# A two-layer graph kernel on one core: the arithmetic of the layer-norm factors moves from GpSimd to VectorE, and GpSimd keeps the power

## The chip, the core and the metric

The kernel runs on one core of a Trainium2 chip. A core has five engines with queues of their own: TensorE (PE, matrix multiply; PEld is its weight load), VectorE (DVE), ScalarE (ACT), GpSimd (POOL) and SyncE (SP, which here only issues the loads). They meet through semaphores. The metric is the device time of one execution in microseconds (us); lower is better. A difference of 0.2% (about 4.6 us here) is about what a measurement of this kernel can tell from no change.

## The reference

There are 8192 rows of 128 features and one 8192 x 8192 matrix `adj`. Everything is float32.

```
# layer 0
xw    = x @ weight
Vxw   = adj @ xw
scale = sum(d_list * filt * d_list, axis=0)
x     = layernorm(x + adj @ (scale[:, None] * Vxw) + bias)
# layer 1
msg   = adj.T @ x
x     = layernorm(x + msg / adj.sum(axis=0)[:, None])      # a degree of zero gives 0
```

So the matrix meets the features three times, and between those times stands a row-wise layer norm: mean and variance over the 128 features of each row, then (v - mean) / sqrt(var + 1e-5).

## The kernel before

**Tiles and phases.** The 8192 columns are cut into 8 chunks of 1024. A block is one 1024 x 1024 piece of the matrix, loaded as 8 units of 128 x 1024 (512 KB each). Phase 1 computes adj @ xw, phase 2 adj @ (scale * Vxw), phase 3 adj.T @ x. In phase 1 the block also serves the part of phase 2 that is ready (a "dual" block), so phase 2 itself has only the remaining blocks: 8 or fewer per chunk, falling by one from chunk to chunk. In phase 3 each of the 8 chunks has 8 blocks.

**One unit.** A float32 unit is split in two parts so that TensorE can multiply it at its fast format: ScalarE copies it to `hi` (L376, L380), VectorE subtracts, `lo = raw - hi` (L456), and TensorE issues hi x w_hi, hi x w_lo and lo x w_hi, six matmuls of 512 columns (L567). The features of a block are split likewise, by halves, into `w_hi` (ScalarE, L362) and `w_lo` (VectorE, L444). The buffers are `raw` (8 units, in phase 3 another 8 in `partial`), `hi` (8 units) and `lo` (4 units). So VectorE can be at most four units ahead of TensorE, and ScalarE at most eight.

**The order of work.** Nothing is scheduled by a tool: every engine walks the same list of blocks (`walk`), and at given units a hook runs the work that a finished chunk needs. `epilogue` of an engine says what stands at which quarter (two units) of which of the next blocks. For a finished chunk, ScalarE copies the sums out of PSUM (`copy_out`), TensorE turns them (`transpose`), VectorE adds them up (`add_up`, in phase 3 also `add_residual`) and computes BN_STATS in two halves (`first_half`, `last_half`, L521), GpSimd makes the norm factors of the chunk's 8 x 128 rows (`norm_factors`, L319 to L334, ten operations on 128 x 8 numbers), and ScalarE applies them (`norm_rows`, L401: eight activations with `scale=rstd` and `bias=shift`, in two halves of four). I call the sixteen times that this happens norm steps 0 to 15: steps 0 to 7 for the chunks of layer 0, 8 to 15 for those of layer 1.

**Where the hooks stand.** In steps 0 to 5 the last BN_STATS of a chunk stand after unit 3 of one block, and ScalarE's first norm half stands after unit 1 of the next block. In step 6 all of VectorE's part stands after unit 7 of a block and ScalarE's first half after unit 3 of the next. In step 7 the last BN_STATS stand after unit 5, and in steps 8 to 14 after unit 3; ScalarE's first half again stands after unit 1 of the next block. Step 15 has no matrix work behind it. ScalarE waits at L398 for `norm_ready`, with all later `hi` and `w_hi` in the queue behind that wait.

## Time and profile before

| what | value |
|---|---|
| time, median of 3 runs | 2300.74 us (2300.37 to 2301.49) |
| span of the profiled execution | 2298.1 us, so 2.6 us lie around the span if that execution took the median time |
| PE, DVE, ACT, POOL busy | 2193.1 (95%), 1834.1 (80%), 1617.9 (70%), 173.6 us (8%) |
| mean granted TensorE clock | 0.978 of full speed |

The profile shows one execution. The span is the time from its first to its last instruction; the runs' own times, which hold a little more, are those of the first line. Busy shares are means over the three phases: phase 1 lasts until about 1205 us, phase 2 until about 1545 us, phase 3 until about 2245 us in its full blocks, and the rest is the last chunk's tail. The norm steps lie in the last three stretches alone.

### The profile page before, as it was taken

The numbers are of one execution on the slowest core, as the hardware profiler recorded it, in microseconds if no ns is written. First come the engines' busy times: TensorE is split into PE (matmuls) and PEld (weight loads), VectorE is DVE, ScalarE is ACT, GpSimd is POOL, SyncE is SP. The second block draws the span as 40 slices with busy tenths as digits, with TensorE's granted clock in tenths as the row PEclk, the third lists the DMA queues.
The fourth block names the chain that finished last, engine by engine and source line by source line (L and its number), as shares of the span: only waits on it lengthen the run. The fifth ranks groups of instructions, "written<-read, shape, count | busy, mean of one in ns | idle before, by whom it ended". The sixth has DMA issues, their size and how long they took to land.

```text
span 2298.1 us, 34465 instructions
## 1 busy us (share of the span) xinstructions
PE 2193.1 (95%) x9678; PEld 1801.4 (78%) x9678; DVE 1834.1 (80%) x1819; ACT 1617.9 (70%) x2329; POOL 173.6 (8%) x178
## 2 busy tenths in 40 slices
PE   8999999999999999999998999879999999999996
PEld 7888888888888888888886877658787777778775
DVE  6888696877666656687797988779898898989986
ACT  7888685766555545575686887767787687777875
POOL 0000000000000000000003112220202102021020
PEclk9999999999999999999998999899999999999998
DMA  9999797877776767688897998889998999999993
GB/s 342 341 343 340 257 352 244 295 269 264 232 256 202 252 192 221 215 306 279 277 375 259 384 342 320 283 302 391 331 390 320 373 360 327 372 337 379 362 327 134
DMA packets 199102, 697.99 MB, mean 304 GB/s; under 512 B 21441, under 2 KB 30017, under 8 KB 198977
## 3 DMA queue, kind: packets, MB, share of 16 engines
q1 hardware_dynamic: 197392, 692.21, 84.9%
q0 software_dynamic: 1152, 4.19, 0.5%
q8 instruction: 44, 0.72, 0.1%
q14 instruction: 82, 0.66, 0.1%
q10 hardware_dynamic: 432, 0.20, 0.0%
HBM read 692.32 MB, written 4.19 MB: 303 GB/s over the span
## 4 chain that ended last, share of the span: by engine, by line
issue 89%; POOL 7%; DMA 2%; ACT 1%; POOLq 0%; ACTq 0%
POOL var L319 5%; DMA out<-rows 2%; POOL half_rstd L329 1%; ACT rows L401 1%; ACT hi L380 0%; POOL mean L331 0%; POOL var L326 0%; POOL spread L323 0%; POOL var L324 0%; POOL spread L321 0%; POOL mean L320 0%; POOL rstd L332 0%; POOL shift L334 0%; ACT features L401 0%; ACTq L370 0%
## 5 line engine op out<-in xcount | busy, mean ns | idle before, releaser
L456 DVE TENSOR_TENSOR lo<-raw,hi 128x1024 fp32r<-128x1024 f32 x1064 | 1261.4, 1222 | 339.6 <-PE side L567 263.1
L567 PE MATMUL main<-hi,w_hi 128*128 128x512 f32 x2512 | 796.2, 399 | 71.0 <-ACT hi L380 63.0
L567 PE MATMUL main<-lo,w_hi 128*128 128x512 f32 x2512 | 786.8, 395 | 0.0
L567 PE MATMUL main<-hi,w_lo 128*128 128x512 f32 x2512 | 786.1, 395 | 0.0
L567 PEld LDWEIGHTS main<-hi,w_hi 128*128 128x128 f32 x2512 | 474.7, 191 | 180.1 <-ACT hi L380 73.0
L362 ACT ACTIVATE w_hi<-features 128x512 fp32r<-128x512 f32 (+3 forms) x328 | 230.5, 703 | 501.8 <-PE side L567 336.4
L567 PEld LDWEIGHTS main<-lo,w_hi 128*128 128x128 f32 x2512 | 477.0, 191 | 106.6 <-DVE lo L456 7.1
L380 ACT ACTIVATE hi<-raw 128x1024 fp32r<-128x1024 f32 x552 | 548.8, 1046 | 16.6 <-DMA raw<-AT 8.9
L567 PEld LDWEIGHTS main<-hi,w_lo 128*128 128x128 f32 x2512 | 479.6, 191 | 101.8
L376 ACT ACTIVATE hi<-raw 128x1024 fp32r<-128x1024 f32 x512 | 533.7, 1047 | 0.9 <-DMA raw<-AT 0.7
L456 DVE TENSOR_TENSOR lo<-partial,hi 128x1024 fp32r<-128x1024 f32 x248 | 288.7, 1222 | 45.7 <-ACT hi L380 44.9
L444 DVE TENSOR_TENSOR w_lo<-features,w_hi 128x512 fp32r<-128x512 f32 (+1 forms) x328 | 255.1, 778 | 49.3 <-ACT w_hi L362 38.5
L319 POOL TENSOR_TENSOR var<-stats 128x8 f32<-128x8 f32 x16 | 114.2, 7140 | 2067.7 <-DVE stats L521 2067.7
L380 ACT ACTIVATE hi<-partial 128x1024 fp32r<-128x1024 f32 x248 | 245.4, 1044 | 0.0
L567 PE MATMUL side<-hi,w_hi 128*128 128x512 f32 x560 | 172.7, 390 | 0.0
L567 PE MATMUL side<-hi,w_lo 128*128 128x512 f32 x560 | 172.6, 390 | 0.0
L567 PE MATMUL side<-lo,w_hi 128*128 128x512 f32 x560 | 172.5, 390 | 0.0
L567 PEld LDWEIGHTS side<-hi,w_lo 128*128 128x128 f32 x560 | 105.1, 188 | 21.8
L567 PEld LDWEIGHTS side<-lo,w_hi 128*128 128x128 f32 x560 | 105.1, 188 | 21.8
L567 PEld LDWEIGHTS side<-hi,w_hi 128*128 128x128 f32 x560 | 105.1, 188 | 21.8
L376 ACT ACTIVATION_READ_ACCUMULATOR hi<-raw (+1 forms) x512 | 95.2, 186 | 0.0
L401 ACT ACTIVATE features<-rows,shift,rstd 128x128 f32<-128x128 f32 x64 | 26.2, 480 | 68.6 <-POOL shift L334 68.6
(58 smaller groups left out, 342.1 us busy)
## 6 DMA issues: line engine op xcount, KB each, us to landing
raw<-AT SPq DMA_DIRECT2D x800, 512.0 KB, 4.9
raw<-A SPq DMA_DIRECT2D x264, 512.0 KB, 5.5
partial<-A SPq DMA_DIRECT2D x248, 512.0 KB, 5.5
partial<-x SPq DMA_DIRECT2D x8, 512.0 KB, 7.0
out<-rows POOLq DMA_DIRECT2D x8, 512.0 KB, 5.6
d_sb<-d ACTq DMA_DIRECT2D x1, 96.0 KB, 2.4
filt_sb<-filt ACTq DMA_DIRECT2D x1, 96.0 KB, 4.5
w_sb<-weight SPq DMA_DIRECT2D x1, 64.0 KB, 2.2
```

Source lines behind the costliest of these rows:

```text
L319: pool.tensor_tensor(var4[:, :], even[:, :, 2], odd[:, :, 2], ALU.add)
L329: pool.tensor_tensor(half_rstd[:, :], var4[:, :], minus_half[:, :], ALU.pow).then_inc(factor_step, 1)
L362: act.activation(w_hi[:, half, ops, :], features[:, ops, bass.ds(J * CHUNK + half * HB, HB)], ACT.Copy).then_inc(w_hi_ready, 1)
L376: done = act.activation(hi[:, u, part], slots[which][:, u, part], ACT.Copy, accum_out=deg_parts[:, I, at])
L380: act.activation(hi[:, u, :], slots[which][:, u, :], ACT.Copy).then_inc(hi_ready, 1)
L401: done = act.activation(to, rows[:, t, :], ACT.Identity, bias=shift[:, t:t + 1], scale=rstd[:, t:t + 1])
L444: dve.tensor_tensor(w_lo[:, half, ops, :], features[:, ops, bass.ds(J * CHUNK + half * HB, HB)], w_hi[:, half, ops, :].bitcast(F32), ALU.s ...
L456: dve.tensor_tensor(lo[:, u % LO_RING, :], slots[which][:, u, :], hi[:, u, :].bitcast(F32), ALU.subtract).then_inc(lo_ready, 1)
L567: done = pe.matmul(into[n][:, b, :], weights[2 * w + op][k], tile[:, k * CHUNK + b * BANK:k * CHUNK + (b + 1) * BANK], start=start and k = ...
```

## The change

Nine of the ten small operations of `norm_factors` move to VectorE; GpSimd keeps the power, var4 ** -0.5. VectorE's new `variance` (six operations) stands directly behind the last BN_STATS of a chunk, and its new `factors` (three operations, behind a wait on the power) stands at a hook of its own: one quarter later in steps 0 to 5 and 7, two quarters later in steps 8 to 14, directly behind `variance` in steps 6 and 15. There are two new semaphores, `var_ready` and `half_rstd_ready`. No load or store, and no hook of another engine, moves.

```
--- before.py
+++ after.py
@@ -137,6 +137,8 @@
         residual_added = sem("residual_added")
         stats_ready = sem("stats_ready")
         factor_step = sem("factor_step")
+        var_ready = sem("var_ready")
+        half_rstd_ready = sem("half_rstd_ready")
         norm_ready = sem("norm_ready")
         scaled = sem("scaled")
         normed = sem("normed")
@@ -311,27 +313,8 @@
 
             def norm_factors(chunks):
 
-
-
-                even, odd = stats[:, :, 0:3], stats[:, :, 3:6]
-                step = 5 * chunks
-                pool.wait_ge(stats_ready, 2 * chunks + 2)
-                pool.tensor_tensor(var4[:, :], even[:, :, 2], odd[:, :, 2], ALU.add)
-                pool.tensor_tensor(mean2[:, :], even[:, :, 1], odd[:, :, 1], ALU.add)
-                pool.tensor_tensor(spread[:, :], even[:, :, 1], odd[:, :, 1], ALU.subtract).then_inc(factor_step, 1)
-                pool.wait_ge(factor_step, step + 1)
-                pool.tensor_tensor(spread[:, :], spread[:, :], spread[:, :], ALU.mult)
-                pool.tensor_scalar(var4[:, :], var4[:, :], 4.0 / P, 4.0 * EPS, ALU.mult, ALU.add).then_inc(factor_step, 1)
-                pool.wait_ge(factor_step, step + 2)
-                pool.tensor_tensor(var4[:, :], var4[:, :], spread[:, :], ALU.add).then_inc(factor_step, 1)
-
-                pool.wait_ge(factor_step, step + 3)
-                pool.tensor_tensor(half_rstd[:, :], var4[:, :], minus_half[:, :], ALU.pow).then_inc(factor_step, 1)
-                pool.wait_ge(factor_step, step + 4)
-                pool.tensor_tensor(mean2[:, :], mean2[:, :], half_rstd[:, :], ALU.mult)
-                pool.tensor_tensor(rstd[:, :], half_rstd[:, :], half_rstd[:, :], ALU.add).then_inc(factor_step, 1)
-                pool.wait_ge(factor_step, step + 5)
-                pool.tensor_tensor(shift[:, :], zero_col[:, 0:TILES], mean2[:, :], ALU.subtract).then_inc(norm_ready, 1)
+                pool.wait_ge(var_ready, chunks + 1)
+                pool.tensor_tensor(half_rstd[:, :], var4[:, :], minus_half[:, :], ALU.pow).then_inc(half_rstd_ready, 1)
 
             with pool.Fori(0, NC) as c:
                 norm_factors(c)
@@ -521,17 +504,42 @@
                         done = dve.bn_stats(stats[:, t, :], rows[:, t, :])
                     done.then_inc(stats_ready, 1)
 
+                rows_before = m - NC
+
+                def variance():
+                    even, odd = stats[:, :, 0:3], stats[:, :, 3:6]
+                    dve.wait_ge(stats_ready, 2 * rows_before + 2)
+                    dve.wait_ge(normed, 2 * rows_before) if not is_first(rows_before) else None
+                    dve.tensor_tensor(var4[:, :], even[:, :, 2], odd[:, :, 2], ALU.add)
+                    dve.tensor_tensor(mean2[:, :], even[:, :, 1], odd[:, :, 1], ALU.add)
+                    dve.tensor_tensor(spread[:, :], even[:, :, 1], odd[:, :, 1],
+                                      ALU.subtract).then_inc(factor_step, 1)
+                    dve.wait_ge(factor_step, 3 * rows_before + 1)
+                    dve.tensor_tensor(spread[:, :], spread[:, :], spread[:, :], ALU.mult)
+                    dve.tensor_scalar(var4[:, :], var4[:, :], 4.0 / P, 4.0 * EPS, ALU.mult,
+                                      ALU.add).then_inc(factor_step, 1)
+                    dve.wait_ge(factor_step, 3 * rows_before + 2)
+                    dve.tensor_tensor(var4[:, :], var4[:, :], spread[:, :], ALU.add).then_inc(var_ready, 1)
+
+                def factors():
+                    dve.wait_ge(half_rstd_ready, rows_before + 1)
+                    dve.tensor_tensor(rstd[:, :], half_rstd[:, :], half_rstd[:, :], ALU.add)
+                    dve.tensor_tensor(mean2[:, :], mean2[:, :], half_rstd[:, :], ALU.mult).then_inc(factor_step, 1)
+                    dve.wait_ge(factor_step, 3 * rows_before + 3)
+                    dve.tensor_tensor(shift[:, :], zero_col[:, 0:TILES], mean2[:, :],
+                                      ALU.subtract).then_inc(norm_ready, 1)
+
                 first_half = lambda: statistics(range(TILES // 2))
-                last_half = lambda: statistics(range(TILES // 2, TILES))
+                last_half = lambda: (statistics(range(TILES // 2, TILES)), variance())
                 if kind == 1:
                     return {3: keep_rows}, {}, {}, {}
                 if kind == 3:
-                    return {3: add_up}, {1: add_residual, 3: first_half}, {1: last_half}, {}
+                    return {3: add_up}, {1: add_residual, 3: first_half}, {1: last_half, 3: factors}, {}
                 if chunk == NC - 2:
-                    return {3: lambda: (add_up(), first_half(), last_half())}, {}, {}, {}
+                    return {3: lambda: (add_up(), first_half(), last_half(), factors())}, {}, {}, {}
                 if chunk == NC - 1:
-                    return {}, {0: add_up, 1: first_half, 2: last_half}, {3: invert_degrees}, {}
-                return {3: add_up}, {0: first_half, 1: last_half}, {}, {}
+                    return {}, {0: add_up, 1: first_half, 2: last_half, 3: factors}, {3: invert_degrees}, {}
+                return {3: add_up}, {0: first_half, 1: last_half, 2: factors}, {}, {}
 
 
             dve.memset(side[0][:, :, :], 0.0).then_inc(side_zeroed, 1)
```

The instructions of VectorE in phase 2, step 2, before the change. The rows stand behind the first two `lo` of the block; each row is a line, an operation, what it writes from what, and what it waits for.

```order
L456 TENSOR_TENSOR lo<-raw,hi 128x1024 [waits unit_done,hi_ready] x2
L521 BN_STATS stats<-rows 128x6 [waits released]
L521 BN_STATS stats<-rows 128x6 x3
L444 TENSOR_TENSOR w_lo<-features,w_hi 128x512 [waits w_hi_ready]
L456 TENSOR_TENSOR lo<-raw,hi 128x1024 [waits unit_done,hi_ready] x4
L444 TENSOR_TENSOR w_lo<-features,w_hi 128x512 [waits w_hi_ready]
L456 TENSOR_TENSOR lo<-raw,hi 128x1024 [waits unit_done,hi_ready] x4
L444 TENSOR_TENSOR w_lo<-features,w_hi 128x512 [waits w_hi_ready]
L456 TENSOR_TENSOR lo<-raw,hi 128x1024 [waits unit_done,hi_ready] x4
```

The same place after the change, from the third operation of `variance` on. The `lo` of L456 is now L439, `w_lo` of L444 is now L427, BN_STATS of L521 is now L504.

```order
L515 TENSOR_TENSOR spread<-stats 128x8
L518 TENSOR_TENSOR spread<-spread 128x8 [waits factor_step]
L519 TENSOR_SCALAR var<-var 128x8
L522 TENSOR_TENSOR var<-var,spread 128x8 [waits factor_step]
L427 TENSOR_TENSOR w_lo<-features,w_hi 128x512 [waits w_hi_ready]
L439 TENSOR_TENSOR lo<-raw,hi 128x1024 [waits unit_done,hi_ready] x2
L526 TENSOR_TENSOR rstd<-half_rstd 128x8 [waits half_rstd_ready]
L527 TENSOR_TENSOR mean<-mean,half_rstd 128x8
L529 TENSOR_TENSOR shift<-zero_col,mean 128x8 [waits factor_step]
L439 TENSOR_TENSOR lo<-raw,hi 128x1024 [waits unit_done,hi_ready] x2
L427 TENSOR_TENSOR w_lo<-features,w_hi 128x512 [waits w_hi_ready]
L439 TENSOR_TENSOR lo<-raw,hi 128x1024 [waits unit_done,hi_ready] x4
```

Between the fourth and the sixth `lo` of the block's second half there is now a place where VectorE waits for GpSimd; six small operations stand ahead of the next `w_lo`, and two `lo` stand between them and the wait.

VectorE in phase 3, the last of the steps 8 to 14, before the change, from the last BN_STATS on.

```order
L521 BN_STATS stats<-rows 128x6 [waits residual_added]
L521 BN_STATS stats<-rows 128x6 x3
L444 TENSOR_TENSOR w_lo<-features,w_hi 128x512 [waits w_hi_ready]
L456 TENSOR_TENSOR lo<-raw,hi 128x1024 [waits unit_done,hi_ready] x4
L444 TENSOR_TENSOR w_lo<-features,w_hi 128x512 [waits w_hi_ready]
L456 TENSOR_TENSOR lo<-partial,hi 128x1024 [waits unit_done,hi_ready] x4
L444 TENSOR_TENSOR w_lo<-features,w_hi 128x512 [waits w_hi_ready]
L456 TENSOR_TENSOR lo<-partial,hi 128x1024 [waits unit_done,hi_ready] x4
```

The same place after the change.

```order
L513 TENSOR_TENSOR var<-stats 128x8 [waits normed,stats_ready]
L514 TENSOR_TENSOR mean<-stats 128x8
L515 TENSOR_TENSOR spread<-stats 128x8
L518 TENSOR_TENSOR spread<-spread 128x8 [waits factor_step]
L519 TENSOR_SCALAR var<-var 128x8
L522 TENSOR_TENSOR var<-var,spread 128x8 [waits factor_step]
L427 TENSOR_TENSOR w_lo<-features,w_hi 128x512 [waits w_hi_ready]
L439 TENSOR_TENSOR lo<-raw,hi 128x1024 [waits unit_done,hi_ready] x4
L526 TENSOR_TENSOR rstd<-half_rstd 128x8 [waits half_rstd_ready]
L527 TENSOR_TENSOR mean<-mean,half_rstd 128x8
L529 TENSOR_TENSOR shift<-zero_col,mean 128x8 [waits factor_step]
L427 TENSOR_TENSOR w_lo<-features,w_hi 128x512 [waits w_hi_ready]
```

Here `w_lo` and four `lo` stand between `variance` and the wait, and the next block's `w_lo` stands behind it.

GpSimd in the first of its two loops (steps 0 to 7) before the change, from the first operation to the power.

```order
L336 ISA
L319 ISA
L319 TENSOR_TENSOR var<-stats 128x8 [waits stats_ready]
L320 TENSOR_TENSOR mean<-stats 128x8
L321 TENSOR_TENSOR spread<-stats 128x8
L322 ISA
L323 TENSOR_TENSOR spread<-spread 128x8 [waits factor_step]
L324 TENSOR_SCALAR var<-var 128x8
L325 REGISTER_ALU
L326 TENSOR_TENSOR var<-var,spread 128x8 [waits factor_step]
L328 REGISTER_ALU
L329 TENSOR_TENSOR half_rstd<-var,minus_half 128x8 [waits factor_step]
```

The same loop after the change.

```order
L319 ISA
L317 ISA
L317 TENSOR_TENSOR half_rstd<-var,minus_half 128x8 [waits var_ready]
L319 REGISTER_ALU
L319 COMPARE_AND_BRANCH
```

The power is now the only operation of a turn, and waits for VectorE's `var_ready`.

## Rows read from the trace of the kernel before

**Rows 1.** The page's first lines: span, and busy time of each engine.
```profile
span 2298.1 us, 34465 instructions
...
PE 2193.1 (95%) x9678; PEld 1801.4 (78%) x9678; DVE 1834.1 (80%) x1819; ACT 1617.9 (70%) x2329; POOL 173.6 (8%) x178
```

**Rows 2.** Waits, 1205 to 1545 us: who waited for whom, us in total, times, longest.
```profile
ACT features L401 <- POOL shift L334: 68.6, 8, 9.3
DVE lo L456 <- ACT hi L380: 44.2, 7, 6.4
DVE w_lo L444 <- ACT w_hi L362: 19.6, 9, 6.8
```

**Rows 3.** Waits, 1545 to 2245 us.
```profile
ACT rows L401 <- POOL shift L334: 59.2, 7, 9.4
DVE lo L456 <- ACT hi L380: 44.9, 7, 6.4
PE main L567 <- ACT hi L380: 31.0, 7, 5.0
DVE w_lo L444 <- ACT w_hi L362: 10.6, 7, 1.6
DVE w_lo L444 <- issue: 9.4, 2, 4.8
DVE lo L456 <- PE main L567: 0.6, 3, 0.2
```

**Rows 4.** GpSimd in order of time, step 9: start, us, operation, [idle before].
```profile
1727.15 7.98 POOL L319 TENSOR_TENSOR var<-stats 128x8 f32<-128x8 f32 x1 [76.07 <-DVE stats L521]
...
1736.37 1.66 POOL L329 TENSOR_TENSOR half_rstd<-var,minus_half 128x8 f32<-128x8 f32 x1
1738.11 0.20 POOL L331 TENSOR_TENSOR mean<-mean,half_rstd 128x8 f32<-128x8 f32 x1
```

**Rows 5.** VectorE in order of time, step 9.
```profile
1726.97 0.68 DVE L444 TENSOR_TENSOR w_lo<-features,w_hi 128x512 fp32r<-128x512 f32 x1
1727.57 4.63 DVE L456 TENSOR_TENSOR lo<-raw,hi 128x1024 fp32r<-128x1024 f32 x4
1732.11 0.69 DVE L444 TENSOR_TENSOR w_lo<-features,w_hi 128x512 fp32r<-128x512 f32 x1
1732.71 2.36 DVE L456 TENSOR_TENSOR lo<-partial,hi 128x1024 fp32r<-128x1024 f32 x2
1741.49 2.36 DVE L456 TENSOR_TENSOR lo<-partial,hi 128x1024 fp32r<-128x1024 f32 x2 [6.42 <-ACT hi L380]
1745.36 0.69 DVE L444 TENSOR_TENSOR w_lo<-features,w_hi 128x512 fp32r<-128x512 f32 x1 [1.50 <-ACT w_hi L362]
```

**Rows 6.** ScalarE in order of time, steps 9, 6 and 15.
```profile
1738.78 1.65 ACT L401 ACTIVATE rows<-rows,shift,rstd 128x128 f32<-128x128 f32 x4 [8.09 <-POOL shift L334]
...
1505.09 1.65 ACT L401 ACTIVATE features<-rows,shift,rstd 128x128 f32<-128x128 f32 x4 [8.78 <-POOL shift L334]
...
2289.18 3.18 ACT L401 ACTIVATE rows<-rows,shift,rstd 128x128 f32<-128x128 f32 x8 [9.28 <-POOL shift L334]
```

**Rows 7.** GpSimd and VectorE in order of time, steps 6 and 15.
```profile
1496.34 5.12 POOL L319 TENSOR_TENSOR var<-stats 128x8 f32<-128x8 f32 x1 [14.76 <-DVE stats L521]
...
1496.76 4.62 DVE L456 TENSOR_TENSOR lo<-raw,hi 128x1024 fp32r<-128x1024 f32 x4
...
2285.34 0.20 POOL L319 TENSOR_TENSOR var<-stats 128x8 f32<-128x8 f32 x1 [57.34 <-DVE stats L521]
```

**Rows 8.** VectorE's small dependent operations near 1547 us, in order of time.
```profile
1547.54 0.22 DVE L466 SCALAR_TENSOR_TENSOR abs_deg<-inv_deg 128x64 f32<-128x64 f32 x1
1547.80 0.20 DVE L469 TENSOR_SCALAR no_inv<-abs_deg 128x64 uint32<-128x64 f32 x1
```

**Rows 9.** Stretches: busy us per engine, then granted clock, DMA share, GB/s.
```profile
1224.60:1230.00 5.40, 5.34 (x12) 3.85 (x12) 3.77 (x4) 5.40 (x10) 0.00 (x0) 0.50 0.55 182
1551.00:1554.50 3.50, 3.50 (x10) 2.75 (x10) 3.50 (x4) 2.65 (x3) 0.00 (x0) 0.52 1.01 380
```

## The prediction

> **What bounds the kernel now.** I read the page first. TensorE is busy for 95% of the span, VectorE for 80%, GpSimd for 8% [rows 1], so by shares alone a change to GpSimd's work should be worth nothing. The waits by stretch say otherwise. In phase 2 and in the full blocks of phase 3 ScalarE stands still for 68.6 and 59.2 us, eight and seven times, until GpSimd's `shift` is there [rows 2, 3]. Behind that wait stand `hi` and `w_hi`, so VectorE then waits for ScalarE: 44.2 + 19.6 us and 44.9 + 10.6 us. VectorE's other waits there are 9.4 us that no engine causes and 0.6 us for TensorE [rows 3]. So from 1205 us on VectorE has no slack towards TensorE: what it loses at a norm step is not caught up, and the distance from one step to the next is VectorE's work plus its waits. I therefore count in VectorE's time.
>
> Next I looked at one step in order of time, to see why GpSimd is late. In step 9 the operation `var` takes 7.98 us [rows 4], although the same operation takes 0.20 us in step 15 [rows 7]. While it stands there, VectorE runs `w_lo` and `lo` without a gap from 1726.97 to 1732.71 + 2.36 = 1735.07 [rows 5], and `var` ends at 1727.15 + 7.98 = 1735.13, 0.06 us later. In step 6 the run of VectorE is shorter and ends at 1501.38; `var` takes 5.12 us and ends at 1501.46 [rows 7]. In step 15 VectorE has nothing behind its statistics. So `var` waits until VectorE stops, and VectorE stops only when it has no `hi`, because ScalarE is already waiting for the factors: a ring of three engines, which breaks when the buffers are dry. Then `var` and the other nine run, ScalarE starts its activations at 1738.78 [rows 6], VectorE gets its first `hi` at 1741.49 after 6.42 us, and after a second wait of 1.50 us the second half of `w_lo` runs at 1745.36 [rows 5]. That is 7.9 us of VectorE per step. Seven steps of phase 2 have this pattern (44.2 us in seven waits); step 6 has another, told below.
>
> **The change part by part.** *The power stays on GpSimd and also reads SBUF*, so I take it to be held off by VectorE's run as `var` was. But VectorE now waits for it at `factors`, which ends the run early, wherever that hook stands. That is the gain.
>
> *The nine operations on VectorE.* The trace has none of 128 x 8. The nearest are 128 x 64, which follow each other, dependent, at 1547.54 and 1547.80 [rows 8]: 0.26 us from start to start, an upper bound, 2.3 us for nine. The lower bound is nothing. Five of the nine have to wait for a result of this engine, and the others can follow without a gap; 56 columns less and four without a gap let me estimate 0.8 us for `variance` and 0.35 us for `factors`, 1.15 us per step.
>
> *The wait at `factors`.* The power takes 1.66 us, and its follower starts 0.08 us after it (1736.37 + 1.66 to 1738.11 [rows 4]). With a hand-over at each end I take 1.9 us. It is bounded by 0 (the power runs while VectorE works, and is done at the hook) and by what `var` lost in step 9, 7.78 us more than the power itself. I take 1.9 because both ends of `var` in rows 4 and 7 lie at the end of VectorE's run. Queued behind this wait are all later `lo` and `w_lo`, so TensorE runs dry for a moment in each step.
>
> *What is late next.* From ScalarE's first activation (1738.78) to the `w_lo` of the second half (1745.36) ScalarE needs 6.6 us [rows 5, 6]; this chain stays. In steps 8 to 14 VectorE has only `w_lo` and four `lo` between `factors` and that `w_lo`, 0.60 + 4.54 = 5.1 us by the starts 1726.97, 1727.57 and 1732.11 [rows 5], so it waits another 1.5 us. In steps 0 to 5 the hook stands after two `lo` instead of four, two more stand behind it (2.3 us), 7.4 us in all, and this wait is gone. Step 7 has `w_lo` and four `lo` behind its hook as steps 8 to 14 have.
>
> So VectorE's time per step falls by:
> - steps 0 to 5: 7.9 - 1.15 - 1.9 = 4.85 us, six times: 29.1
> - steps 7 and 8 to 14: 7.9 - 1.15 - 1.9 - 1.5 = 3.35 us, eight times: 26.8
> - step 6: ScalarE's chain sets its end. Its activations start at 1505.09 [rows 6]; `var` could start at 1496.34 [rows 7]. After the change they follow `variance`, a power that nothing holds off (VectorE waits at once) and `factors`: 0.8 + 0.1 + 1.66 + 0.1 + 0.45 = 3.1 us, so about 1499.4: 5.7
> - step 15: GpSimd's ten take 2289.18 - 2285.34 = 3.84 us [rows 6, 7]; the same 3.1 us, less 0.1 for the start, replace them: 0.8
>
> The sum is 62.4 us. The first 1205 us don't change, and the loads, which deliver 380 GB/s where they are asked for it [rows 9], get shorter pauses and no more bytes. Span 2298.1 - 62.4 = 2235.7; with the 2.6 us around it 2238.3 us. The profiled execution's own time is not among the runs shown, so I set it to their median.
>
> *A check from TensorE's side.* It stops for 31.0 us, seven times, in phase 3 [rows 3], and after such a stop its granted clock is 0.50, the lower level of 1.2 GHz, for some 5 us [rows 9]. After the change `w_lo` of the next block comes about 1.5 to 2 us late instead of `hi` 4 to 5 us. After a stop of 1.9 us the clock was 0.52 for 3.5 us once [rows 9], 1.7 us lost. So TensorE loses about 4 us per step where it lost about 7; it should not become the bound, but it comes near.
>
> **A rule that speaks against it.** The excess of `var` over 0.20 us could also belong to whatever operation comes first in a turn of GpSimd's loop. The Trainium skill says something of this kind (GPSIMD Engine Reference, Instruction dispatch): the first call of a freshly loaded kernel pays a load of about 6 us that no instruction of the profile shows. By its figure the wait at `factors` would grow by 6 us in 14 steps, 84 us, and the sum would end some 22 us slower than before, an estimate from that page; rivals 3 and 4 work the same thing out from the rows. The rows stand against it: the first operation of step 15 took 0.20 us, and the excess of steps 6 and 9 ends with VectorE's run.
>
> **The rivals.**
> 1. *The power is not held off* and is done at the hook. VectorE's wait of 1.9 us is gone in 14 steps: 26.6 us more, 2212 us. For it: no row shows a power beside a VectorE run. Against it: `var`, which reads two operands as the power does.
> 2. *TensorE becomes the bound*: its shorter stops come twice per step and still bring the clock down. The gain is then what TensorE gets back, about 3.3 us in steps 0 to 5, 2.2 in the eight others, 4 in step 6, 0.8 at the end: 42 us, 2258 us. For it: the stop of 1.9 us that did so. Against it: a TensorE that falls behind stops for less at the next step.
> 3. *The first operation's excess belongs to GpSimd's start and runs beside VectorE.* The power then needs 9.4 us from `var_ready` in steps with an excess of 7.8 (4.9 in steps 6 and 7). `factors` starts at 10.4 us behind the statistics in place of 5.6 (steps 0 to 5) and 7.8 (steps 8 to 14), which leaves about 0 and 0.8 us per step, 0.9 in steps 6 and 7 each, 0.8 at the end: some 8 us, 2292 us.
> 4. *Slower: the same excess, but it begins only when VectorE has stopped.* Then every wait at `factors` grows by 7.8 us (4.9 in steps 6 and 7), and the change loses where this is more than the 4.85 or 3.35 us gained: 6 x -2.9, 7 x -4.4, 5.7 - 4.9, 3.35 - 4.9, +0.8, together 48 us slower, 2349 us. It decides at an excess of about 4.2 us. Against it: rows 7, as above.
> 5. *The change does not do what it says*: ScalarE waits for something else at the same place, and the time stays at 2301. Against it: the releaser is `shift` in all fifteen waits [rows 2, 3].
>
> **How the numbers follow.** My forecast has a chance of 0.62, rival 1 has 0.10, rival 2 has 0.14, rival 3 has 0.05, rival 4 has 0.05, rival 5 has 0.04. Faster by over 0.2% hold the forecast and rivals 1 to 3, 0.91; I give 0.90, within 0.2% 0.04, slower 0.06. The forecast's own range comes from the nine operations: from nothing to 2.3 us in 15 steps moves it by 17 us either way, 2221 to 2256. With rivals 1 and 2 at the ends the range is 2212 to 2260 us, and the prediction 2238 us.
>
> **What would show it.** Right: the power's span in the trace lengthened by waiting, about 4.5 us in steps 0 to 5 and 7 us in steps 8 to 14, and 1.65 in steps 6 and 15; VectorE idle for about 1.9 us before `rstd`, with GpSimd as releaser; ScalarE's first activation 3.4 us earlier behind the statistics in steps 8 to 14, 5.7 in the others; no wait of VectorE for `hi`; the 1.5 us wait for `w_hi` left in steps 7 to 14 alone. Wrong: a power of over 2 us that goes on after VectorE has stopped (rivals 3, 4), a short power inside VectorE's run (rival 1), VectorE waiting for TensorE's `unit_done` (rival 2), or small operations of more than 0.2 us each.

## The result: 2208.8 us, outside the predicted range

| | before | after |
|---|---|---|
| median of four runs each | 2300.89 us (2300.37 to 2301.49) | 2208.81 us (2207.49 to 2209.66) |
| span of the profiled execution | 2298.1 us | 2205.8 us |
| mean granted TensorE clock | 0.978 | 0.996 |

The ratio is 0.9601, 95% interval 0.9587 to 0.9614: faster by 4.0%. The prediction was 2238 us with a range of 2212 to 2260, so it was too cautious, and the time lies where rival 1 (the power is not held off, 2212 us) put it.

The page of the changed kernel, to be read beside [rows 1]:

```profile
span 2205.8 us, 34438 instructions
...
PE 2159.8 (98%) x9678; PEld 1778.5 (81%) x9678; DVE 1849.0 (84%) x1963; ACT 1619.4 (73%) x2329; POOL 41.3 (2%) x34
```

VectorE has 14.9 us more work than before, GpSimd 132 us less, and the span is 92.3 us shorter: the gain is in waits. Here are first those between 1200 and 1500 us, then those between 1500 and 2200 us (who waited for whom, us in total, times, longest), which answer to [rows 2, 3]:

```profile
ACT features L384 <- DVE shift L529: 10.9, 5, 3.6
...
DVE rstd L526 <- POOL half_rstd L317: 2.1, 2, 1.8
```
```profile
ACT rows L384 <- DVE shift L529: 30.5, 8, 8.5
...
PE main L575 <- DVE w_lo L427: 10.5, 11, 1.7
DVE w_lo L427 <- ACT w_hi L345: 10.1, 7, 1.5
```

ScalarE waits 41.4 us for the factors, 8.5 of them in step 15; before it was 68.6 + 59.2 us [rows 2, 3] and 9.28 in step 15 [rows 6]. VectorE's waits for `hi`, 44.2 and 44.9 us before, are gone. VectorE waits for the power for 2.1 us up to 1500 us and for 3.9 us in all: 1.8 in each of steps 6 and 15, where `factors` stands directly behind `variance`, and 0.4 in step 7. In the other thirteen steps it does not wait at all. TensorE's seven stops for `hi` of up to 5.0 us [rows 3] are gone; between 1500 and 2200 us it now stops for `w_lo`, eleven times and 1.7 us at most.

Step 9 in order of time: GpSimd (the power of steps 6, 9 and 15; start, us), then VectorE and ScalarE in step 9. They answer to [rows 4 to 7].

```profile
1456.11 1.65 POOL L317 TENSOR_TENSOR half_rstd<-var,minus_half 128x8 f32<-128x8 f32 x1 [17.44 <-DVE var L522]
...
1669.79 2.05 POOL L317 TENSOR_TENSOR half_rstd<-var,minus_half 128x8 f32<-128x8 f32 x1 [77.00 <-DVE var L522]
...
2194.80 1.66 POOL L317 TENSOR_TENSOR half_rstd<-var,minus_half 128x8 f32<-128x8 f32 x1 [57.52 <-DVE var L522]
```
```profile
1669.05 0.17 DVE L515 TENSOR_TENSOR spread<-stats 128x8 f32<-128x8 f32 x1
1669.25 0.17 DVE L518 TENSOR_TENSOR spread<-spread 128x8 f32<-128x8 f32 x1
1669.33 0.17 DVE L519 TENSOR_SCALAR var<-var 128x8 f32<-128x8 f32 x1
1669.53 0.17 DVE L522 TENSOR_TENSOR var<-var,spread 128x8 f32<-128x8 f32 x1
1669.63 0.69 DVE L427 TENSOR_TENSOR w_lo<-features,w_hi 128x512 fp32r<-128x512 f32 x1
1670.24 4.63 DVE L439 TENSOR_TENSOR lo<-raw,hi 128x1024 fp32r<-128x1024 f32 x4
1674.79 0.15 DVE L526 TENSOR_TENSOR rstd<-half_rstd 128x8 f32<-128x8 f32 x1
...
1681.85 0.69 DVE L427 TENSOR_TENSOR w_lo<-features,w_hi 128x512 fp32r<-128x512 f32 x1 [1.44 <-ACT w_hi L345]
```
```profile
1675.26 1.65 ACT L384 ACTIVATE rows<-rows,shift,rstd 128x128 f32<-128x128 f32 x4 [2.78 <-DVE shift L529]
```

The reader is to see three things. The power, which reads two operands in SBUF as `var` did, asks at 1669.79 while VectorE is in `w_lo`, and takes 2.05 us: 0.4 us more than alone (1.65), which brings it to 1670.19 to 1670.24, the point at which VectorE goes on to its next instruction. It is not held off until VectorE stops. It is done at 1671.84, and `rstd` at 1674.79 has no idle time before it. And where one of VectorE's instructions waits for the one before it, the starts stand 0.20 us apart (1669.05 and 1669.25) in place of 0.08 (1669.25 and 1669.33): a pause of about 0.12 us. `variance` has three of these pauses, the last of them just ahead of the operation that releases the power; it turns out to matter.

**Where the 92.3 us came from**, by the starts of `var` before [rows 4, 7] and of the power after. The power starts about 0.9 us later behind the statistics than `var` did (first step: 1211.3 against 1210.4), so 0.93 is added once and taken off at the end.

| stretch | measured | forecast |
|---|---|---|
| steps 0 to 5 (up to step 6: 1496.34 - 1456.11 + 0.93) | 41.2 | 29.1 |
| steps 6 to 8 (230.81 before, 213.68 after) | 17.1 | 12.4 |
| steps 9 to 14 (558.19 before, 525.01 after) | 33.2 | 20.1 |
| step 15 to the end (12.76 - 11.00 - 0.93) | 0.8 | 0.8 |

The forecast charged 14 steps with a wait of 1.9 us at `factors`, 26.6 us; with that term at zero it says 40.5, 16.2, 31.5 and 0.8, which is 3.3 us short of the measured 92.3. No row singles out where these 3.3 us come from.

### The profile page after: what moved, and what is told of

It is laid out like the page before. It is cut to its first block, busy times and chain, and to the rows that moved or that the text cites. A ratio compares the mean times of both kernels' runs of the same rounds, so it can differ in the third digit from the quotient of the medians.

```text
span 2205.8 us, 34438 instructions
## 1 busy us (share of the span) xinstructions
PE 2159.8 (98%) x9678; PEld 1778.5 (81%) x9678; DVE 1849.0 (84%) x1963; ACT 1619.4 (73%) x2329; POOL 41.3 (2%) x34
## 4 chain that ended last, share of the span: by engine, by line
issue 72%; PE 21%; DVE 4%; ACT 2%; DMA 0%; POOL 0%; DVEq 0%; ACTq 0%; POOLq 0%
PE main L575 21%; DVE lo L439 3%; ACT rows L384 1%; DVE w_lo L427 1%; ACT hi L363 1%; DMA out<-rows 0%; PE main L610 0%; POOL half_rstd L317 0%; DVE stats L504 0%; ACT w_hi L345 0%; DVE shift L529 0%; DVE rows L494 0%; DVE rows L489 0%; DVEq L436 0%; DVE inv_deg L446 0%
## 5 line engine op out<-in xcount | busy, mean ns | idle before, releaser
L439 DVE TENSOR_TENSOR lo<-raw,hi 128x1024 fp32r<-128x1024 f32 x1064 | 1260.4, 1219 | 295.9 <-PE side L575 263.1
L575 PE MATMUL main<-hi,w_hi 128*128 128x512 f32 x2512 | 782.1, 393 | 21.5 <-DVE w_lo L427 17.6
L575 PE MATMUL main<-lo,w_hi 128*128 128x512 f32 x2512 | 777.6, 391 | 0.0
L575 PE MATMUL main<-hi,w_lo 128*128 128x512 f32 x2512 | 775.4, 390 | 0.0
L575 PEld LDWEIGHTS main<-hi,w_hi 128*128 128x128 f32 x2512 | 468.0, 188 | 125.5 <-issue 18.0
L575 PEld LDWEIGHTS main<-lo,w_hi 128*128 128x128 f32 x2512 | 469.4, 188 | 105.5 <-DVE lo L439 9.5
L575 PEld LDWEIGHTS main<-hi,w_lo 128*128 128x128 f32 x2512 | 472.3, 188 | 99.4
L439 DVE TENSOR_TENSOR lo<-partial,hi 128x1024 fp32r<-128x1024 f32 x248 | 287.0, 1216 | 0.0
L427 DVE TENSOR_TENSOR w_lo<-features,w_hi 128x512 fp32r<-128x512 f32 (+1 forms) x328 | 254.2, 775 | 29.3 <-ACT w_hi L345 18.5
L317 POOL TENSOR_TENSOR half_rstd<-var,minus_half 128x8 f32<-128x8 f32 x16 | 32.4, 2023 | 2091.0 <-DVE var L522 2091.0
L384 ACT ACTIVATE rows<-rows,shift,rstd 128x128 f32<-128x128 f32 x64 | 26.2, 482 | 30.5 <-DVE shift L529 30.5
```

Source lines behind the costliest of these rows:

```text
L317: pool.tensor_tensor(half_rstd[:, :], var4[:, :], minus_half[:, :], ALU.pow).then_inc(half_rstd_ready, 1)
L384: done = act.activation(to, rows[:, t, :], ACT.Identity, bias=shift[:, t:t + 1], scale=rstd[:, t:t + 1])
L427: dve.tensor_tensor(w_lo[:, half, ops, :], features[:, ops, bass.ds(J * CHUNK + half * HB, HB)], w_hi[:, half, ops, :].bitcast(F32), ALU.s ...
L439: dve.tensor_tensor(lo[:, u % LO_RING, :], slots[which][:, u, :], hi[:, u, :].bitcast(F32), ALU.subtract).then_inc(lo_ready, 1)
L575: done = pe.matmul(into[n][:, b, :], weights[2 * w + op][k], tile[:, k * CHUNK + b * BANK:k * CHUNK + (b + 1) * BANK], start=start and k = ...
```

## The experiments

All times are set against runs of the kernel before on the same chip. Of each edit the lines that carry it are shown; new tiles, new semaphores and renumbered waits are left out. The question was why `var` stood for 8 us behind VectorE's run and the power, in the same place, for 0.4. The expectations number theories in the order in which they were formed; here they are named by what they say.

**The operands' step.** `var` reads every sixth number of `stats`, the power two dense tiles. e1 gives the kernel before dense operands, e2 the power strided ones.

```
 e1, on the kernel before
-        stats = sb("stats", [P, TILES, 6])
+        stats = sb("stats", [P, 6, TILES])
...
-                        done = dve.bn_stats(stats[:, t, :], rows[:, t, :])
+                        done = dve.bn_stats(stats[:, :, t], rows[:, t, :])
 e2, on the changed kernel
+        var4_wide = sb("var4_wide", [P, TILES, 6])
+        var4 = var4_wide[:, :, 2]
+        minus_half_wide = sb("minus_half_wide", [P, TILES, 6])
+        minus_half = minus_half_wide[:, :, 2]
```

> The kernel before, with the statistics stored field by field (6 x 8 instead of 8 x 6 numbers per partition), so that the first three operations of the norm factors read 8 neighbouring numbers in place of every sixth; all ten operations stay on GpSimd. Theory 1 (the step of the operands: an operation of GpSimd with a step of 24 bytes is held off for VectorE's whole run, one with neighbouring numbers only until VectorE's next instruction boundary): var falls from 7.98 us to about 0.5 us, the other nine wait for a boundary each, ScalarE's first activations come 2 to 4 us earlier, 2240 to 2270 us. Rival 2 (the operation: additions are held off, the power is not) and rival 3 (the place: what comes first behind the statistics, or has others queued behind it, is held off): var stays at 7.98 us, 2301 us.

> The changed kernel, with var4 and minus_half stored with a step of 24 bytes, so that the power reads every sixth number; nothing else changes. Theory 1 (step): the power is held off until VectorE waits for it at factors, so it takes 4.5 us in steps 0 to 5 and 7 us in steps 8 to 14 and VectorE stands still about 1.9 us per step there: the forecast made before the result, about 2238 us. Rivals 2 and 3 (operation, place): the power stays at 2.0 us, 2209 us.

e1: 2299.68 us, ratio 0.9996 (0.9986 to 1.0005), `var` still 7.97 us. e2: 2208.44 us, 0.9598 (0.9582 to 0.9614), the power still 2.04. The step of the operands has no part in it.

**The kind of operation.** Perhaps only the power gets in, and arithmetic does not. e4 is the changed kernel with `factors` back on GpSimd behind the power, and no `factors` on VectorE.

```
+                pool.wait_ge(half_rstd_ready, 2 * chunks + 1)
+                pool.tensor_tensor(mean2[:, :], mean2[:, :], half_rstd[:, :], ALU.mult)
+                pool.tensor_tensor(rstd[:, :], half_rstd[:, :], half_rstd[:, :], ALU.add).then_inc(half_rstd_ready, 1)
+                pool.wait_ge(half_rstd_ready, 2 * chunks + 2)
+                pool.tensor_tensor(shift[:, :], zero_col[:, 0:TILES], mean2[:, :], ALU.subtract).then_inc(norm_ready, 1)
```

> The changed kernel with the six operations of variance on VectorE, but the three of factors back on GpSimd behind the power (all read neighbouring numbers), and no wait of VectorE. Theory 1 (step): each of them waits for a boundary of VectorE at most, ScalarE's factors come about 5 us behind the statistics, VectorE saves 0.35 us per step and most of its wait for w_hi: about 2197 us. Rival 2 (the operation): the multiplication behind the power is held off until VectorE stops, ScalarE starts about 10 us behind the statistics: about 2280 us. Rival 3 (the place: only the first operation is held off): as theory 1.

2220.61 us, ratio 0.9649 (0.9633 to 0.9665). GpSimd's four operations in step 9, in order of time:

```profile
1684.63 2.05 POOL L317 TENSOR_TENSOR half_rstd<-var,minus_half 128x8 f32<-128x8 f32 x1 [76.97 <-DVE var L527]
1686.77 0.74 POOL L319 TENSOR_TENSOR mean<-mean,half_rstd 128x8 f32<-128x8 f32 x1
1687.47 1.17 POOL L320 TENSOR_TENSOR rstd<-half_rstd 128x8 f32<-128x8 f32 x1
1688.72 1.06 POOL L322 TENSOR_TENSOR shift<-zero_col,mean 128x8 f32<-128x8 f32 x1
```

Arithmetic gets in too, each at one of VectorE's boundaries: it takes 0.74 to 1.17 us where alone it takes 0.20 [rows 4]. So the kind of operation is not it. But neither theory had this price: from the first of the three to the end of `shift` it is 3.0 us (1686.77 to 1689.78), where ScalarE started 0.67 us after the first in the kernel before (1738.11 [rows 4] to 1738.78 [rows 6]); the time is 12 us above the changed kernel.

**GpSimd's own queue.** In the kernel before, two more operations stand ready behind `var`. e7 lets them wait until `var` is done.

```
-                pool.tensor_tensor(var4[:, :], even[:, :, 2], odd[:, :, 2], ALU.add)
+                pool.tensor_tensor(var4[:, :], even[:, :, 2], odd[:, :, 2], ALU.add).then_inc(factor_step, 1)
+                pool.wait_ge(factor_step, step + 1)
```

> The kernel before, with GpSimd waiting for var before it issues the next two operations, so that one operation alone stands ready behind the statistics as the power does in the changed kernel. Theory 5 (queue): var falls under 1.3 us, 2265 to 2290 us. Theories 4 and 6: var stays near 8 us, 2301 to 2304 us.

2302.53 us, ratio 1.0009 (0.9997 to 1.0020), `var` 7.98: no.

**What VectorE does ahead of its run.** e6 adds one 128 x 8 operation after the last BN_STATS of the kernel before, without a wait; e5 adds a wait there and no operation; e8 puts a BN_STATS behind `variance` in the changed kernel and lets that release the power.

```
 e6   + dve.tensor_tensor(scrap[:, :], ones[:, 0:TILES], ones[:, TILES:2 * TILES], ALU.add)
 e5   + dve.wait_ge(stats_ready, 2 * (m - NC) + 2)
 e8   - dve.tensor_tensor(var4[:, :], var4[:, :], spread[:, :], ALU.add).then_inc(var_ready, 1)
      + dve.tensor_tensor(var4[:, :], var4[:, :], spread[:, :], ALU.add)
      + dve.bn_stats(scrap[:, :], rows[:, TILES - 1, :]).then_inc(var_ready, 1)
```

> The kernel before, with one 128 x 8 addition of two constant tiles on VectorE directly behind the last BN_STATS of a chunk, without a wait. Theory 4 (pause): no pause, so var stays near 8 us, 2301 to 2303 us. A variant of it (not the pause, but a small operation with two inputs between BN_STATS and the run lets GpSimd in): var falls under 1.3 us, 2265 to 2285 us. Theories 5 and 6: var stays near 8 us, 2301 to 2303 us.

> The kernel before, and VectorE waits for its own last BN_STATS of a chunk before it goes on (a pause of some 0.1 us at the head of its run). Theory 4 (the head of the run: GpSimd is held off for a whole run of VectorE that follows BN_STATS without a pause, and gets in at every boundary of a run behind a pause): var falls from 7.98 us to under 1.3 us, the others wait for a boundary each, about 1 us, until VectorE stops 8 us behind the statistics; ScalarE starts about 2 us earlier per step, 2265 to 2285 us. Theory 5 (the queue: three operations of GpSimd stand ready one behind the other) and theory 6 (what BN_STATS releases is held off, by whatever way): var stays near 8 us, 2301 to 2304 us.

> The changed kernel, with one more BN_STATS into a spare tile as the last operation of variance, and this BN_STATS, not the addition ahead of it, releases GpSimd. VectorE's run now follows a BN_STATS without a pause, as in the kernel before. Theories 4 and 6: the power is held off until VectorE waits at factors, 4.5 us in steps 0 to 5 and 7 us in steps 8 to 14, about 2241 us. Theory 5 (queue): the power stays at 2.0 us, about 2212 us.

e6: 2302.27 us, ratio 1.0007 (0.9996 to 1.0018). e8: 2212.07 us, 0.9616 (0.9588 to 0.9644), the power 2.02 us: a BN_STATS at the head of the run does not hold GpSimd, where theories 4 and 6 had 2241 us. e5: 2261.76 us, 0.9832 (0.9804 to 0.9861). **One wait of VectorE for its own last instruction, and nothing else, makes the kernel before 39 us faster.** `var` in e5 and in the kernel before (number, then shortest, median and longest in ns):

```profile
L319 POOL TENSOR_TENSOR var<-stats x16: 196/702/1249, 1209.9 to 2246.2; 128x8 f32<-128x8 f32 x16
```
```profile
L319 POOL TENSOR_TENSOR var<-stats x16: 198/7980/7995, 1210.4 to 2285.3; 128x8 f32<-128x8 f32 x16
```

So it is the pause: GpSimd gets in if VectorE has paused just before (in steps 8 to 13 of e5 `var` asks within the pause itself). The gain is less than the 92 us of the change, as the operations behind `var` still run beside VectorE: in step 9 of e5 the next five take 0.66 to 1.19 us each, in place of about 0.20.

**How long a pause lasts.** e10 (kernel before) pauses one half of the statistics earlier, after the BN_STATS of `first_half`; e11 (kernel before) pauses after the first of the last four BN_STATS; e9 (changed kernel) lets an added small operation release the power two `lo` later in steps 0 to 5 and 8 to 14 (directly behind `variance` in the others), and moves `factors` of steps 0 to 5, which stands behind the second `lo` of the block's second half, one quarter later.

```
 e10  + dve.wait_ge(stats_ready, 2 * (m - NC) + 1)                 # behind first_half
 e11  + dve.bn_stats(stats[:, TILES // 2, :], rows[:, TILES // 2, :]).then_inc(first_stat, 1)
      + dve.wait_ge(first_stat, m - NC + 1)
      + statistics(range(TILES // 2 + 1, TILES))
 e9   + dve.tensor_tensor(scrap[:, :], ones[:, 0:TILES], ones[:, TILES:2 * TILES], ALU.add).then_inc(var_ready, 1)
      - return {3: add_up}, {0: first_half, 1: last_half, 2: factors}, {}, {}
      + return {3: add_up}, {0: first_half, 1: last_half, 2: release, 3: factors}, {}, {}
```

> The kernel before, with VectorE waiting for its own first four BN_STATS of a chunk before it goes on, so that its pause lies 3 us (steps 0 to 5) to 6 us (steps 8 to 14) ahead of the moment when GpSimd asks, behind add_up and ahead of the last four BN_STATS. Theory 7 (age): var stays near 8 us, 2301 to 2303 us. Theory 8 (state): if what sets it lies ahead of the pause (add_up, which reads PSUM, or the long run itself), var gets in at the next boundary and the time falls to about 2262 us as with the pause behind the last BN_STATS; if the last four BN_STATS set it, var stays near 8 us, 2301 to 2303 us.

> The kernel before, with VectorE waiting for the first of the last four BN_STATS of a chunk, so that its pause is followed by three BN_STATS (0.6 us) and then by the gapless run in which GpSimd asks. Theories 7 and 8 with a state set ahead of the pause: var gets in at the next boundary, about 2262 us. Theory 8 with a state that three BN_STATS in a row set: var stays near 8 us, 2301 to 2303 us.

> The changed kernel, with GpSimd released not by the last addition of variance but by a further 128 x 8 addition of constants that VectorE runs one quarter (two lo, 2.9 us) later in steps 0 to 5 and 8 to 14; factors stands a quarter later too in steps 0 to 5, and not in steps 8 to 14. GpSimd's request so comes in the middle of a gapless run. Theory 7 (age: a gapless run of VectorE shuts GpSimd out once it is some instructions old, and a request at its head is let in): the power is held off until VectorE waits at factors, VectorE stands still about 1.9 us per step, about 2245 us. Theory 8 (a state: something ahead of the last pause of VectorE shuts GpSimd out, and a pause of VectorE clears it for the run that follows): the power takes 1.7 to 2.7 us, and only the later hook of steps 0 to 5 costs, about 2218 us.

e10: 2302.35 us, ratio 1.0007 (0.9996 to 1.0018). e11: 2265.75 us, 0.9845 (0.9816 to 0.9873), `var` 0.57 us. e9: 2226.14 us, 0.9673 (0.9645 to 0.9701), the power 2.56 us, so let in at the next boundary. e10 holds both answers in one run; GpSimd in steps 5 and 6:

```profile
1472.20 7.99 POOL L319 TENSOR_TENSOR var<-stats 128x8 f32<-128x8 f32 x1 [30.19 <-DVE stats L521]
...
1498.69 0.57 POOL L319 TENSOR_TENSOR var<-stats 128x8 f32<-128x8 f32 x1 [14.90 <-DVE stats L521]
```

In step 5 two `lo` and four BN_STATS lie between the pause and the request, in step 6 four BN_STATS alone. By time the runs can't be sorted: e9's power asks some 3 us after the pause and is let in. Counting VectorE's instructions from its last pause to the one in which GpSimd's first operation of the step asks sorts them: the first in e5, the second in the changed kernel, the third in e8, the fourth in e11, the fifth in e10's step 6 and the sixth in e9 are let in; the seventh in e10's steps 0 to 5 is held. The rival left was something about BN_STATS and `lo` together, since e9 has no BN_STATS.

**The count.** e12 is e9 with the release after four `lo` and `factors` yet one quarter later, in steps 8 to 14 too (the eighth instruction, no BN_STATS). e13, e14 and e15 are the changed kernel with eight, four and five small additions on other data behind `variance`, the last of which releases the power: GpSimd asks in the tenth, the sixth and the seventh instruction, all within 0.9 us of the pause.

```
 e12  - return {3: add_up}, {0: first_half, 1: last_half, 2: release, 3: factors}, {}, {}
      + return {3: add_up}, {0: first_half, 1: last_half, 3: release}, {0: factors}, {}
 e13  + for k in range(8):                       # e14: 4, e15: 5
      +     done = dve.tensor_tensor(scrap[:, k, :], ones[:, 0:TILES], ones[:, TILES:2 * TILES], ALU.add)
      + done.then_inc(var_ready, 1)
```

> The changed kernel, with the power released further into VectorE's run: by an added 128x8 add after the fourth `lo` behind variance (about 8 instructions and 5.9 us after VectorE's last pause, no BN_STATS among them), and factors a quarter later again. Two theories are left. By the first (age), a GpSimd instruction is held when VectorE has issued about seven or more instructions without a pause: the power then stands at 4.5 us or more in steps 0 to 5 and 8 to 14, until VectorE itself waits at factors, VectorE waits for it about 1.8 us in each of these steps, and the time is about 2285 us (2226 of the run with the earlier release, and 14 steps of some 2.3 us of later factors and 1.8 us of wait). By the second (it needs BN_STATS between the pause and the request, beside long operations), nothing is held here: the power takes 1.65 to 2.6 us and the time is about 2258 us.

> The changed kernel, with eight more 128x8 adds of VectorE on other data behind variance, the last of which releases the power: nine instructions since VectorE's last pause, but under 1 us, no BN_STATS and no long operation among them. Age counted in instructions: the power is held through the w_lo and four `lo` that follow, 6 us or more in steps 8 to 14, VectorE waits for it 1.8 us a step, about 2245 us. The theory that BN_STATS or long operations since the pause make the difference: the power takes 2.0 us as in the changed kernel, and the time is about 2218 us (2209, and 14 to 16 steps of 0.6 us of added VectorE work).

> The changed kernel with four added 128x8 adds behind variance, the last of which releases the power: GpSimd asks during VectorE's sixth instruction since its pause. If the count of instructions alone decides, with the bound between the sixth (let in, two `lo` after variance) and the seventh (held, in the run with a pause ahead of the last quarter's BN_STATS), the power is let in: 2.0 us in steps 8 to 14 and about 2214 us (2209 and 16 steps of 0.35 us). If the bound for small instructions lies lower, or the added adds themselves hold it: 6.5 us and about 2239 us.

> The same with five added adds: GpSimd asks during the seventh instruction since the pause, 0.09 us later than in the run with four. If the count decides with that bound, the power is held through the run: 6.5 us in steps 8 to 14 and about 2239 us. If time or work decides, it is as with four adds: 2.0 us and about 2215 us.

e12: 2281.88 us, ratio 0.9915 (0.9887 to 0.9944); the power 4.3 us in steps 0 to 5 and 8 to 14. In its step 7 two `lo` stand between `variance` and the release, GpSimd asks in the fifth instruction, and the power takes 2.02. e13: 2240.55 us, 0.9736 (0.9707 to 0.9764). VectorE in its step 9, then the power there:

```profile
1687.46 0.17 DVE L523 TENSOR_TENSOR var<-var,spread 128x8 f32<-128x8 f32 x1
1687.55 0.70 DVE L525 TENSOR_TENSOR scrap<-ones 128x8 f32<-128x8 f32 x8
1688.16 0.68 DVE L428 TENSOR_TENSOR w_lo<-features,w_hi 128x512 fp32r<-128x512 f32 x1
1688.77 4.62 DVE L440 TENSOR_TENSOR lo<-raw,hi 128x1024 fp32r<-128x1024 f32 x4
1694.94 0.17 DVE L530 TENSOR_TENSOR rstd<-half_rstd 128x8 f32<-128x8 f32 x1 [1.55 <-POOL half_rstd L318]
```
```profile
1688.34 6.57 POOL L318 TENSOR_TENSOR half_rstd<-var,minus_half 128x8 f32<-128x8 f32 x1 [77.57 <-DVE scrap L525]
```

Eight additions of 0.6 us together turn a power of 2.05 us into one of 6.57, which gets in only as VectorE stops at 1693.39 to wait for it. Beside [rows 5] this is the picture that the prediction drew, in a kernel where VectorE's run is old enough: power 4.3 and 6.6 us, VectorE's wait 1.55.

The bound: e14 2215.85 us, ratio 0.9631 (0.9603 to 0.9659); e15, with one addition of 0.08 us more, 2232.99 us, 0.9705 (0.9677 to 0.9733). The power in e14's steps 8 and 9, then in e15's steps 8 to 11:

```profile
1586.54 2.02 POOL L318 TENSOR_TENSOR half_rstd<-var,minus_half 128x8 f32<-128x8 f32 x1 [99.64 <-DVE scrap L525]
...
1676.23 2.03 POOL L318 TENSOR_TENSOR half_rstd<-var,minus_half 128x8 f32<-128x8 f32 x1 [77.34 <-DVE scrap L525]
```
```profile
1594.74 6.56 POOL L318 TENSOR_TENSOR half_rstd<-var,minus_half 128x8 f32<-128x8 f32 x1 [98.12 <-DVE scrap L525]
...
1686.08 2.04 POOL L318 TENSOR_TENSOR half_rstd<-var,minus_half 128x8 f32<-128x8 f32 x1 [77.37 <-DVE scrap L525]
...
1780.70 6.58 POOL L318 TENSOR_TENSOR half_rstd<-var,minus_half 128x8 f32<-128x8 f32 x1 [82.50 <-DVE scrap L525]
...
1872.09 2.03 POOL L318 TENSOR_TENSOR half_rstd<-var,minus_half 128x8 f32<-128x8 f32 x1 [77.63 <-DVE scrap L525]
```

In e14 the power is let in in 13 of the 14 steps with a run beside it (4.29 us in step 4, the one held); in e15 it is held in 11 of them, and let in in steps 9, 11 and 13. So the bound lies at the sixth or seventh instruction and is not sharp there. e15's 2233 falls 6 us short of the expected 2239. Of the 17 us between e14 and e15 one or two are the added addition of sixteen steps and the rest ten more held steps, some 1.6 us each by estimate, so the three steps let in make up about 5 of these 6.

**What the count leaves out.** The runs above were sorted by GpSimd's first operation of a step. The kernel before has ten, and e11 shows the later ones: in its step 9 the fourth to the seventh ask in the seventh to the tenth instruction since VectorE's pause, and all four are let in at the next boundary. These are the fourth and the seventh, the power:

```profile
1711.02 1.06 POOL L324 TENSOR_TENSOR spread<-spread 128x8 f32<-128x8 f32 x1
...
1713.90 2.52 POOL L330 TENSOR_TENSOR half_rstd<-var,minus_half 128x8 f32<-128x8 f32 x1
```

In e13 the power asked in the tenth instruction as well and was held for 6.57 us. So the distance from the pause does not decide alone: in e11 GpSimd had been let in one boundary earlier. If the count starts anew where GpSimd is let in, each of these four asks in the first instruction, and every request in the traces of these runs sorts as the first ones do. This counting was made on runs that were there; none was made to test it.

**A better place for `factors`.** Since the power is ready 3 us before its hook, e3 sets `factors` of steps 8 to 14 one quarter earlier.

```
-                    return {3: add_up}, {1: add_residual, 3: first_half}, {1: last_half, 3: factors}, {}
+                    return {3: add_up}, {1: add_residual, 3: first_half}, {1: last_half, 2: factors}, {}
```

> The changed kernel, with factors in steps 8 to 14 one quarter earlier (after two lo of the second half in place of four, as in steps 0 to 5). If the power is ready 2.9 us behind the statistics whatever VectorE does, factors finds it ready there too, ScalarE starts 2.3 us earlier, and VectorE's wait of 1.44 us for w_hi in each of the seven steps goes: about 2199 us. If the power is let in only because VectorE stops or because of what stands behind it, VectorE waits at the earlier hook: 2209 us or more.

2200.36 us, ratio to the kernel before 0.9562 (0.9546 to 0.9578), 8.4 us below the changed kernel: the fastest kernel here. VectorE's 10.1 us of waits for `w_hi` are gone, seven times 1.44, and ScalarE waits less for the factors between 1500 and 2200 us:

```profile
ACT rows L384 <- DVE shift L529: 14.6, 8, 8.5
```

## Why the prediction was wrong, step by step

1. *What bounds the kernel*: right. The ring of ScalarE, VectorE and GpSimd is gone with its cause; the waits for `hi` have left the list, and the first 1205 us have the same work.
2. *"The power stays on GpSimd and also reads SBUF, so I take it to be held off by VectorE's run as `var` was"*: **wrong, and the step that failed.** Of the wait of 1.9 us that follows from it ("I take 1.9 because both ends of `var` in rows 4 and 7 lie at the end of VectorE's run"), zero was measured in 13 of 14 steps and 0.4 in step 7. The lower bound of that term was the truth. What I left out was that the change itself alters VectorE's run: `variance` has short pauses, the last of them directly ahead of the operation that releases the power, so a young run stands where an old one stood, and by e5, e9 and e12 to e15 this decides whether GpSimd's first operation gets in. Both readings of `var` were right for the kernel before.
3. *The nine operations*: right in size, though four of them, not five, wait for a result of VectorE, and a fifth for the power. They take 0.15 to 0.17 us each; `variance` from 1668.88 to the `w_lo` at 1669.63 is 0.75 us and the gap before it, 0.87 in all (forecast 0.8), `factors` 1674.79 to 1675.18, 0.39 (forecast 0.35).
4. *What is late next*: right. The wait of 1.5 us for `w_hi` stayed in steps 7 to 14 and nowhere else, 1.44 us in step 9; e3 took it out of steps 8 to 14 and was 8.4 us faster.
5. *Steps 6 and 15*: right. In both VectorE stops at once, the power takes 1.65 us, and the pauses have nothing to change. ScalarE's activations of step 6 start at 1458.27, 3.06 us behind the start of `variance` at 1455.21 (forecast 3.1). Steps 6 to 8 together gave 0.9 us more than their forecast without the wait.
6. *TensorE's clock* (rival 2): TensorE is busy for 98% of the span, but it did not become the bound. From 1200 us on VectorE waited for TensorE's matmuls in `lo` once, for 0.2 us, and e3, which takes only a wait of VectorE away, was faster still. The stretch from 1682.00 on holds a stop of step 9 (TensorE busy for 0.83 of 1.50 us); the one behind it has a granted clock of 1.00, the level of 2.4 GHz, where two longer stops before were followed by 0.50 and 0.52 [rows 9]:

```profile
1682.00:1683.50 1.50, 0.83 (x4) 0.67 (x4) 1.50 (x2) 1.50 (x2) 0.00 (x0) 1.00 1.00 366
1683.50:1690.00 6.50, 6.50 (x30) 5.20 (x29) 6.50 (x8) 6.50 (x9) 0.00 (x0) 1.00 1.02 408
```

7. *The chances*: rival 1 had 0.10, and the range ended at its 2212 us. It fell out of the range because the sum without the wait was another 3.3 us low. "Against it: `var`, which reads two operands as the power does" weighed only what GpSimd does; the state of VectorE was the other half.

The power is GpSimd's first and only arithmetic of each step here, starts 0.24 to 0.26 us behind the start of the addition that releases it in all sixteen, and takes 1.65 us where VectorE stops at once. The load of a freshly called kernel that the prediction weighed (the Trainium skill, GPSIMD Engine Reference, Instruction dispatch) is not to be seen in any step.

## What to carry to other kernels

When a change moves work from one engine to another, ask what it does to the rhythm of both, and not only to their busy time: here a pause inside the moved work freed the operation that stayed behind. Where GpSimd's small operations show a duration that ends with VectorE's run, a wait of VectorE for its own last instruction, directly behind the one that releases them, is an edit of one line, worth 39 us of 2301 here. And where a term of the sum has two ends far apart and nothing in the trace that decides, its lower end deserves more than a chance of 0.10.

## What the runs showed of the hardware

In these runs a GpSimd operation on two SBUF operands that is released while VectorE runs `w_lo` and `lo` without a gap waits either for VectorE's next instruction boundary (0.4 to 1.1 us) or for the end of the whole run (`var` stood for 7.98 us in place of 0.20, through seven further instructions of VectorE). For GpSimd's first operation behind a pause of VectorE (about 0.12 us was enough), what decides is how many instructions VectorE has started since that pause: up to the sixth it was let in, with one exception in e14; in the seventh it was held in all six of e10's steps 0 to 5 and in 11 of 14 in e15; in the eighth and tenth always (e10, e12, e13). BN_STATS count as much as `lo` and as additions of 0.08 us; time since the pause does not decide (let in after 3.2 us in e9, held after 0.6 us in e15). An operation that follows another one of GpSimd, let in shortly before, was let in up to the tenth instruction (e11).

The Trainium skill has a rule on this (SBUF — State Buffer, Who interferes with whom, and its summary table): a VectorE instruction with two SBUF inputs contends with a GpSimd instruction that reads SBUF, and the second to issue blocks until the first is finished. The runs with a fresh pause agree, one boundary each; the 7.98 us over a run of instructions do not, and there the measurement decides. Nor was VectorE seen to be blocked in its turn: four `lo` took 4.63 us with the power among them (step 9 after) and 4.63 without [rows 5].

What in the chip counts VectorE's instructions is not shown, nor whether GpSimd's being let in starts the count anew or works in another way. All pauses tried here are waits of VectorE for an instruction of its own. Nor is it settled why e15 let the power in in every other step of phase 3.
